# Moving the softmax denominators behind the value products, their spread two batches later, and VectorE's side work to other steps

## What was changed

Denominators (`denominators`) leave `between` and come at the end of a batch, behind its value products. The spread (`spread_out`) stays in `between`, but two batches behind the denominators. In a batch without projection pieces the first of the two sets of value products goes between the two sets of scores. On VectorE the residual sums stand ahead of a step's add instead of behind it; inverting and multiplying go to odd steps; the row statistics of a tile go to the next step at which a group begins (a diagonal step, which has no add of its own unless the group has one step). The projection pieces begin two steps later.

```diff
         for n in range(len(groups)):
-            at = (begins[n] + lengths[n] + 2) // 2
+            at = (begins[n] + lengths[n] + 1) // 2
             den_at.append(max(at, den_at[-1] + 2) if n else at)
...
             if p < len(pairs) - 2:
-                names = (13, 22, 28, 28, 30, 38, 38, 39, 44, 45) if second else (4, 6, 12, 12, 14, 20, 20, 22, 27, 28)
+                names = (13, 24, 30, 30, 32, 40, 40, 41, 46, 47) if second else (4, 8, 14, 14, 16, 22, 22, 23, 28, 29)
                 base = (p + 1) * PAIR
             elif p == len(pairs) - 2:
-                names = (11, 18, 22, 22, 24, 30, 30, 31, END, END) if second else (4, 6, 10, 10, 12, 16, 16, 18, 22, 23)
+                names = (11, 20, 24, 24, 26, 30, 30, 31, END, END) if second else (4, 8, 12, 12, 14, 18, 18, 19, 23, 24)
...
-            return [base + at for at in names]
+            at = [base + at for at in names]
+            statistics = at[SUM1]
+            if p < len(pairs) - 2:
+                statistics = min(first for first in begins if first >= at[SUM1])
+                at[DEVIATION], at[SCALE_ROW] = statistics + 1, statistics + 6
+                at[LARGEST] = min([first for first in begins if 0 <= first - statistics - 7 <= 4] + [statistics + 7])
+            return at + [statistics]
...
             for s in range(STEPS):
+                if s in sum0_at:
+                    add_residual(sum0_at[s], 0)
+                if s in sum1_at:
+                    add_residual(sum1_at[s], 1)
                 if s < STEPS:
                     n, t = steps[s]
...
-                if s in sum0_at:
-                    add_residual(sum0_at[s], 0)
-                if s in sum1_at:
-                    add_residual(sum1_at[s], 1)
-                if s % 2 == 0 and s // 2 in group_of_den:
+                if s % 2 == 1 and s // 2 in group_of_den:
                     invert(group_of_den[s // 2])
-                if s % 2 == 0 and s // 2 - 1 in group_of_den:
+                if s % 2 == 1 and s // 2 - 1 in group_of_den:
                     normalise_group(group_of_den[s // 2 - 1])
                 if s in split_at:
                     lower_attended(split_at[s])
-                if s in sum1_at:
-                    q = sum1_at[s]
+                if s in statistics_at:
+                    q = statistics_at[s]
...
             def between(u):
-                if u in group_of_den:
-                    denominators(group_of_den[u])
-                if u - 1 in group_of_den:
-                    spread_out(group_of_den[u - 1])
+                if u - 2 in group_of_den:
+                    spread_out(group_of_den[u - 2])
                 for q, half, part, parts in fillers.get(u, []):
                     half_projection(q, half, part, parts)
 
             for u in range(BATCHES):
                 scores(2 * u)
                 between(u)
+                single = u >= 1 and u not in fillers
+                if single:
+                    weigh_values(2 * u - 2)
                 scores(2 * u + 1)
+                if u >= 1 and not single:
+                    weigh_values(2 * u - 2)
                 if u >= 1:
-                    weigh_values(2 * u - 2)
                     weigh_values(2 * u - 1)
+                if u in group_of_den:
+                    denominators(group_of_den[u])
```

More of the change, by code:

```diff
@@ L312, in build @@
         WF_ORDER = (6, 7, 4, 5, 0, 1, 2, 3)
+        SPLIT, HALF0, HALF0_END, SUM0, HALF1, HALF1_END, SUM1, DEVIATION, SCALE_ROW, LARGEST, STATISTICS = range(11)
         def places(q):
@@ L327, in places @@
                 base = p * PAIR
-            return [base + at for at in names]
+            at = [base + at for at in names]
[5 more added lines that the diff above has]
+            return at + [statistics]
         def at_place(name):
             return {places(q)[name]: q for q in range(TILES) if places(q)[name] < STEPS}
-        SPLIT, HALF0, HALF0_END, SUM0, HALF1, HALF1_END, SUM1, DEVIATION, SCALE_ROW, LARGEST = range(10)
         split_at, sum0_at, sum1_at, deviation_at = at_place(SPLIT), at_place(SUM0), at_place(SUM1), at_place(DEVIATION)
-        scale_at, largest_at = at_place(SCALE_ROW), at_place(LARGEST)
+        scale_at, largest_at, statistics_at = at_place(SCALE_ROW), at_place(LARGEST), at_place(STATISTICS)
         fillers = {}
```

## The program it belongs to

```python
# x: (2, 2048, 1024), 32 query heads of 32 columns, one key/value head
q = (x @ wq_w.T + wq_b).reshape(b, t, 32, 32)
k1 = x @ wk_w.T + wk_b
v1 = x @ wv_w.T + wv_b
scores = einsum('bqhd,bkd->bhqk', q, k1) / sqrt(32)
scores = where(causal, scores, -inf)
attn = einsum('bhqk,bkd->bqhd', softmax(scores), v1).reshape(b, t, 1024)
x = layernorm(x + attn @ wo_w.T + wo_b)
# then the scaled, clipped product with a 1024 x 1024 weight
x_scale = 448 / max(abs(x)); w_scale = 448 / max(abs(weight))
out = clip(x * x_scale, -448, 448) @ clip(weight * w_scale, -448, 448) / (x_scale * w_scale)
x = layernorm(x + out)
```

## The kernel as it stood

| | before |
|---|---|
| median of 3 runs | 2414.62 us (2413.23 to 2415.41) |
| the profiled execution's own time | 2413.82 us |
| its span | 2411.7 us |
| PE busy | 2338.3 us (97%) |
| PEld busy (weight loads) | 1484.1 us (62%) |
| DVE busy (VectorE) | 1809.0 us (75%) |
| ACT busy (ScalarE) | 1346.0 us (56%) |
| L821, exps: count, mean | 1088, 1023 ns |
| L1118, adds into `acc`: count, mean | 420, 2288 ns |
| L1372, score products: busy | 646.8 us |
| L1384, value products: busy | 525.8 us |
| L1357, projection products: mean of one | 396 to 408 ns |

### Profiler output for the unedited kernel

The page is one execution under the profiler, slowest core; times in us unless marked ns, Lnnn a source line. Parts: engine busy times, 40 slices in busy tenths (PEclk is TensorE's granted clock), DMA queues, the critical chain, the costliest instruction groups (busy, mean ns, idle before and its releaser), DMA issues.

```text
span 2411.7 us, 34838 instructions
## 1 busy us (share of the span) xinstructions
PE 2338.3 (97%) x13933; PEld 1484.1 (62%) x13933; DVE 1809.0 (75%) x1466; ACT 1346.0 (56%) x1459; POOL 640.1 (27%) x381
## 2 busy tenths in 40 slices
PE   8999998899999999999999999999999998999998
PEld 6887776345555555555555555555555556888887
DVE  6455447798889888889899988988888885444444
ACT  3433334777777777777777777777777772000000
POOL 1000002011323222232222222322223222666663
PEclk9999999999999999999999999999999999999999
DMA  7777875211311222121211122122212222222221
GB/s 279 258 266 258 285 261 198 41 36 47 78 45 45 64 55 60 45 67 45 67 45 45 54 69 56 45 54 58 67 45 58 61 71 107 87 87 89 93 87 61
DMA packets 160249, 231.60 MB, mean 96 GB/s; under 512 B 9614, under 2 KB 109934, under 8 KB 158318
## 3 DMA queue, kind: packets, MB, share of 16 engines
q1 hardware_dynamic: 136494, 178.27, 25.5%
q10 hardware_dynamic: 23616, 51.39, 5.7%
HBM read 140.50 MB, written 89.13 MB: 95 GB/s over the span
## 4 chain that ended last, share of the span: by engine, by line
PE 71%; DVE 5%; ACT 3%; issue 2%; POOL 1%; DMA 0%; ACTq 0%; DVEq 0%; POOLq 0%
PE bank L1372 20%; PE bank L1384 18%; PE bank L1447 14%; PE bank L1357 13%; ACT prob L821 3%; DVE acc L1118 2%; PE bank L1394 2%; POOL prob L663 1%; PE bank L1437 1%; PE bank L1402 1%; DVE acc L1114 1%; DVE r_den L1073 1%; DVE r_parts L1077 0%; DVE res L1090 0%; DMA wf<-wf_sim_d 0%
## 5 line engine op out<-in xcount | busy, mean ns | idle before, releaser
L821 ACT ACTIVATE prob<-bank 128x1024 f32<-128x1024 f32 x1088 | 1055.8, 1023 | 410.2 <-PE bank L1372 390.2
L1118 DVE TENSOR_TENSOR acc<-acc,prob 128x2048 f32<-128x2048 f32 x420 | 961.1, 2288 | 58.1 <-ACT prob L821 35.1
L1372 PE MATMUL bank<-q_st,keys 98*128 98x512 f32 x2176 | 646.8, 416 | 16.6 <-ACT prob L821 13.2
L1372 PEld LDWEIGHTS bank<-q_st,keys 98*128 98x128 f32 x2176 | 376.2, 189 | 352.7 <-ACT prob L821 259.7
L1384 PE MATMUL bank<-prob,v_t 128*32 128x512 f32 x4352 | 525.8, 601 | 0.0
L663 POOL TENSOR_SCALAR_AFFINE_SELECT prob<-prob 128x1024 f32<-128x1024 f32 x128 | 206.4, 1636 | 743.2 <-ACT prob L821 743.2
L1384 PEld LDWEIGHTS bank<-prob,v_t 128*32 128x32 f32 x4352 | 114.0, 109 | 263.4 <-issue 251.6
L1114 DVE TENSOR_TENSOR acc<-prob 128x2048 f32<-128x2048 f32 x60 | 137.6, 2293 | 118.4 <-ACT prob L821 87.9
L634 POOL TENSOR_SCALAR moments<-moments 128x1 f32<-128x1 f32 x64 | 66.8, 1044 | 596.7 <-DVE moments L878 568.9
L1357 PE MATMUL bank<-wo_hi,att_hi 128*128 128x512 f32 x512 | 209.0, 408 | 14.4 <-issue 11.3
L852 ACT ACTIVATE xs_hi<-bank 128x1024 fp32r<-128x1024 f32 x32 | 32.9, 1029 | 336.3 <-DVE y L883 328.3
(11 more groups left out here) (131 smaller groups left out, 2435.6 us busy)
## 6 DMA issues: line engine op xcount, KB each, us to landing
q_st<-q_hi_d SPq DMA_DIRECT2D x128, 256.0 KB
q_hi_d<-part_hi ACTq DMA_DIRECT2D x64, 256.0 KB, 2.2
q_lo_d<-part_lo ACTq DMA_DIRECT2D x64, 256.0 KB, 2.8
x_row<-x SPq DMA_DIRECT2D x32, 512.0 KB, 3.9
xb_d<-x_row SPq DMA_DIRECT2D x32, 512.0 KB, 3.9
q_st<-q_lo_d SPq DMA_DIRECT2D x64, 256.0 KB
res<-xb_d SPq DMA_DIRECT2D x32, 512.0 KB, 5.5
x_d<-res SPq DMA_DIRECT2D x32, 512.0 KB, 2.7
```

Of the source, the lines that this page charges most:

```text
L821: nc.scalar.activation(prob[:, s % SLOTS, 2 * p:2 * p + 2], bank[:, 2 * p:2 * p + 2], ACT.Exp, scale=SCALE).then_inc(p_done, 1)
L1118: nc.vector.tensor_tensor(acc[:, n % 2], acc[:, n % 2], new, ALU.add).then_inc(acc_done, 1)
L1372: last = nc.tensor.matmul(bank[:, g].rearrange("p (a n) -> p a n", n=P), keys[:, k // QT, k % QT * P:(k % QT + 1) * P], queries[:, :, g], ...
```

## On the chip

Run time went down by 1.6%.

The changed kernel takes 2376.31 us (median of 4 runs, 2376.05 to 2377.28), against 2414.32 us for the kernel before, measured with it: 38.0 us less, a ratio of 0.9843 with a 95% interval of 0.9831 to 0.9855. The predicted time was 2376 us.

The account below looks back on a forecast made before the run. TensorE was taken to bound the attention stage in nearly all of its 272 batches. Gains of 24 + 12 + 6 us less 3 us made 39 us, so 2376 us was predicted, with a range of 2360 to 2400 us.

Parts of the forecast that it names:

- Values between the two scores: Some 20 batches without projection pieces: exps overlap TensorE, VectorE's adds then bound at 4.6 us, 0.75 us less; 12 us gained.
- the first term: Denominators moved behind the value products: 0.85 us a group, 0.38 us less than before; 24 us over 63 groups.
- the third: Waits before projection pieces, 11.3 us: earlier bank release and one more batch for the inverse gain 6 us.
- The bound: Attention stage: TensorE bounds nearly all 272 batches, 5.35 us each; a chain through exps sets 5.36 us in those without pieces.
- Narrow products behind narrow products: Denominators behind the narrow value products find the wide-narrow change already paid both ways: 0.38 us less a group, 24 us.
- Waits before pieces: Before projection pieces: sums ahead of adds release the bank one add (2.29 us) earlier; 6 us of 11.3 us gained.
- VectorE's new wait: VectorE waits for TensorE's sum at a step's head, and the spread lands near the first tile's split; 3 us lost.
- The way to a slower time: VectorE falls behind; exps and scores wait 0.2 us in each of 272 batches, denominators for the last add: 2430 us.

## Looking back

### Why the prediction was right, with terms that were off

The time was forecast at 2376 us and measured at 2376.31 us; the predicted gain of 39 us is the measured 38.0 us. The main cause of the gain is the order of TensorE's program and the waits that it lost, in three parts. Moving denominators and spread, with nothing else, made the stretch with projection pieces 15.3 us shorter (the whole kernel only 8.9 us, 2406.34 us). Values between the two scores in batches without pieces are worth 12.5 us: with them put back the kernel took 2390.73 us, and the whole difference lay in that stretch. Sums ahead of VectorE's adds together with projection pieces two steps later took the last waits away, 13.1 us (28.4 us gained in the stretch with pieces, less the 15.3 us). That the total agrees so closely is luck: the first term was much too large and the third much too small, and the two errors offset each other.

Batches (of two steps each) are numbered 0 to 271; what lies before batch 24 is in the main the stretch without projection pieces.

- **The bound.** TensorE was said to bound nearly all batches, and the exps only those without pieces. That holds in part. Batches that have four, five or six pieces and neither denominators nor spread repeat every 5.36 us all the same, before and after, as long as those without pieces did before; only with eight pieces are they longer, 5.76 us. The second scores show why. From the first to the fourth of them 1.22 us pass with four pieces, 0.99 us with five and 0.77 us with six, since they wait for the exps, and 0.70 us with eight. With six pieces TensorE's work and the exps' chain are thus 0.07 us apart, and what is taken out between first and second scores counts only until the second scores wait. That was missed.
- **Narrow products behind narrow products: estimated 24 us.** The cost between wide products was forecast at 1.23 us for a group, and the distances give 70.5 us / 58 = 1.22 us (its 1.44 us for ordinary pieces was a little high, they take 1.39 us). Behind the values 0.85 us was forecast, and it is 52.1 us / 58 = 0.90 us. So the gross saving is 0.32 us a group, 18.4 us for the 58 groups between batches 24 and 268, or 20 us for all 63 at the same rate. The step that failed is what it is worth net: the second scores' waits for exps grew by 11.4 us in that stretch, and by 11.1 us with denominators and spread moved alone. A batch with denominators and six pieces fell from 6.52 to 6.24 us (medians), one with five only from 6.31 to 6.24 us, and one with four rose from 6.04 to 6.24 us. In the stretch without pieces the four batches with denominators took 3.5 us more, too, with denominators and spread moved alone. The mechanism was isolated with a second set of 32 narrow products that waits for nothing: behind the values it cost 0.87 us, between scores and pieces 1.21 us in a batch with six pieces, and the kernel took 2408.92 us and 2415.28 us. Net that is 0.21 us a set (7.3 us for 34 sets). The Trainium skill, page "TensorEngine Tiling (Array Packing)", section "Key Properties", says that a change of tiling mode, from 128 x 128 to 128 x 32 here, drains TensorE. The trace shows a cost at such a change, not the drain itself: 0.33 us passed from the last score product to the first denominator product and 0.20 us back, where products among themselves follow each other every 0.23 us (wide) and 0.026 us (narrow, on average).
- **Values between the two scores: forecast 12 us.** About right in size: 12.5 us for this alone, though that stretch gained 9.9 us in all. The argument held in the main. A batch fell from 5.36 to 4.50 us, below VectorE's two adds, and TensorE then waited 1.0 us, behind a row of adds, before the first denominators. Some 0.9 us came another way, by the clock: with values between the scores its granted level rose to 2.4 GHz at 426.9 us instead of 431.0 us.
- **Waits before pieces: forecast 6 us of 11.3 us, less 3 us for VectorE's new wait.** This step failed, in the safe direction. All 14.5 us of waits before pieces went, and 8.4 us around the spread with them. The forecast put the waits down to the sums, which would release the bank one add earlier. Fourteen of the eighteen waits in the kernel before ended 0.10 us behind the cut of the attended values, 1.0 us each in most, and only four behind a sum. Both causes had to go. With only the pieces put back two steps earlier, TensorE waited for the cut, up to 1.9 us in ten batches, and the kernel was 12.3 us slower than the changed one; with only the sums put back behind the adds it waited 12.4 us for the sums and was 15.9 us slower. The 3 us that VectorE was to cost at the head of a step are not to be seen: no wait of TensorE for a sum is left.
- **The way to a slower time** was VectorE falling behind and TensorE waiting for its last add. It didn't come about in the change as made, whose denominators and spread come later. It did with them put back and the sums left ahead of the adds: TensorE waited 9.1 us for the inverse and 4.4 us for the last add, and the time was 2410.59 us.
- **The sum.** Between batches 24 and 268 the denominators gave 18.4 - 11.4 = 7.0 us in place of 24 us, and the waits before pieces and around the spread 14.5 + 8.4 = 22.9 us in place of 6 - 3 = 3 us; 1.6 us were lost between scores and values. With 9.9 us before batch 24 that makes the measured 38.3 us, but for rounding. The stage began 0.5 us later, and the last batches gave back some tenths.

What stays open: the parts undone one at a time cost 32.1 + 12.8 + 12.3 + 15.9 = 73 us, nearly twice the change, since each mixture has waits that neither kernel has. How the 13.1 us divide between sums and places can therefore not be said. They are also uncertain by some 1.6 us: in the trace with denominators and spread moved alone TensorE's granted clock stood at 1.2 GHz for 3.4 us in this stretch, which it did in neither kernel. Moving the row statistics to diagonal steps was not tried alone.

### What to carry to other kernels

Put narrow matmuls next to other narrow matmuls where TensorE is the bound: between wide ones the same set cost 0.34 us more in the chain of waits, and 0.21 us more net, each time it ran. Price such a move batch by batch, against the next bound: where another engine sets the period, the saved time becomes a wait, and work taken out of a wait costs its full length in its new place (5.36 to 6.24 us a batch here). When several engines' programs are shifted together, undoing one part measures that mixture and not the part's share, so add a run that makes the part alone, and one that adds the disputed work where nothing waits for it.

### What was unexpected of the hardware

- Behind a value product (512 columns) the first score product starts 0.52 us later, behind a denominator product (128 columns) 0.20 us later. The change of width is therefore nearly free when a short narrow set stands last: 0.41 us from values to denominators and 0.20 us on to the scores, 0.61 us for both, against 0.52 us from values straight to scores.
- The change back to wide products also shows a product later: the first distance among the pieces behind denominators is 0.34 us, where behind scores it is 0.23 us.
